# Two attention and two feed-forward layers on eight cores: ternary weights turned by DMA, bias tiles on ScalarE's queue, row sums moved, new orders

## The chip, the cores and the metric

One Trainium2 chip, all 8 cores, one row of the batch on each, no traffic between cores. The metric is the time of one execution in device microseconds, that of the slowest core, median of the runs.

## The reference, cut to what matters

`x` is (8, 512, 256), the context (8, 64, 256). Four residual steps follow each other, each on a layer norm of x:

```python
x = x + xattn0(ln(x), ctx)      # 16 heads of 16, softmax(q k + bias[rel. position]) v, then @ wo
x = x + moe(ln(x))              # 8 experts, top 1: gate * (x @ expert_w[i] + expert_b[i])
x = x + xattn1(ln(x), ctx)      # with biases, scores / 4
x = x + ffn(ln(x))
# ffn, dims 256 -> 1024 -> 256:
bit(x, w) = x @ (clip(round(w / s), -1, 1) * s).T,   s = mean(|w|) of a row of w
h = bit(x, w_fc) + gate * (x @ v.T @ fast_b.T @ u.T)
y = bit(relu(h) ** 2, w_proj)
```

## The kernel before, in words

Each core works on 512 tokens in two chunks of 256 (`c` = 0 and 1), two tiles of 128 tokens each. Every engine runs its own list of pieces, written out in `PROGRAMS`; a piece `name/chunk` is a function on each engine that takes part in it, and the engines wait for each other by semaphores. `HOMES` names the PSUM banks of each piece (8 banks), and a piece on TensorE waits until the one before it in its bank is freed. An engine does its list strictly in that order: a piece that waits holds all behind it. `WARM` puts matmuls on zeros ahead of some pieces.

Names of pieces, for the layers l = 0 and 1: `n0a`..`n3b` norms (DVE, with the inverse root on POOL), `x0`..`x3` transposes of the normalised x, `q` queries, `ka`/`kb` keys, `va` values, `m` scores in bf16 for the row maxima, `t` their transpose, `s` the scores and exponentials, `w` and `d` the sums and their transpose, `v` weighted values, `r` the inverses turned, `o` the output and residual. Experts: `es`, `et` sums of absolute values on ScalarE (L630), `a0`, `g0`, `f0` a power-of-two scale, `we0`..`we3` high part on ScalarE (L637), low part on DVE (L837), `g` router, `h` and `b` the chosen bias, `ea`/`eb` an expert pair for either token tile, `e0`..`e3` the gated sums. Feed-forward: `st` the row sums of |w| (ScalarE L669 and L673, the scales on DVE), `yf`, `yg`, `yw`, `yx` the rounding on ScalarE (L682), `tf`, `tg`, `tw`, `tx` subtraction and clipping to -1, 0, 1 on DVE (L1021, L1022), `ub` the side matrix on POOL, `l` the side product, `c0`..`c3` hidden blocks, `pa`, `pb`, `ya`, `yb` the outputs.

Both ternary matrices are made with their output rows on the partitions, but the matmuls want the contracted index there. So TensorE turns them: `tf` 16 transposes of the first matrix (L1372), `tw` 16 of the second (L1385), `tu` 8 of the side matrix (L1393), into PSUM; ScalarE copies them into SBUF, five copies of 128x1024 (L690, L696, L700).

The position bias of layer 0 is made of "lines": TensorE multiplies one-hot rows with the table (L1128), ScalarE copies the 48 lines of 224 (L623), SP stores them in HBM (`bl`, L410), waits until they have landed, and reads them back with overlapping access patterns as `bmax` for the maxima (`bm`, L418: two DMAs in pieces of 128 bytes, 2,560 of them) and `bst` for the scores (`bt`, L425: two DMAs in pieces of 320 bytes, 3,072). Only chunk 1 needs them: `m0/1` and `s0/1` (L1229). All loads but the constants and the table are in SP's queue too (L405), in this order: x in two chunks, wq0, expert weights (2 MB), wk0, context, side weights, `bl`, w_proj (1 MB), w_fc (1 MB), `bm`, values and output weights of layer 0, `bt`, then wk and wq of layer 1, expert bias, values and output weights of layer 1, biases.

Of the kernel before, what the change touches and what calls it, by code (L numbers as in the profile page):

```python
# [248 lines left out]
def xattn_ffn(nc, x, ctxT, wq0, wk0, wkq1, wvo, rel, ew, eb3r, bvo, wfc, wp, u, vfb, con, out):  # L249
    es = ExitStack()  # L250
    with es:
# [146 lines left out]
        def _(sp):  # L398
# [9 lines left out]
            def lines_out(c):  # L408
                sp.wait_ge(lines_ready, 1)
                sp.dma_start(ld, lines[:]).then_inc(lines_stored, 16)  # L410

            def bias_keys(c):

                sp.wait_ge(lines_stored, 16)
                sp.wait_ge(zeroed, 1)
                for tile, rows in enumerate((P, TB - P)):
                    src = bass.AP(ld.tensor, tile * P, [[1, rows], [NL, H], [1, S]])
                    sp.dma_start(bmax[0:rows, tile].rearrange("p (h s) -> p h s", h=H), src).then_inc(bmax_loaded, 16)  # L418

            def bias_tokens(c):  # L420

                sp.wait_ge(lines_stored, 16)
                for half in range(2):
                    src = bass.AP(ld.tensor, half * NL, [[1, S], [2 * NL, 3 * NP], [1, TB]])
                    sp.dma_start(bst[half * S:(half + 1) * S].rearrange("p a n t -> p (a n) t"), src).then_inc(bst_loaded, 16)  # L425
# [124 lines left out]
        def _(act):  # L550
# [135 lines left out]
            def ternary_in_copy(c):  # L686
                for k in range(KT):
                    at = place("tf", c, k)
                    act.wait_ge(at.ready, at.turn)
                    act.activation(tfc[:, k], at.psum[:].bitcast(BF16), ACT.Copy).then_inc(at.freed, 1)  # L690

            def ternary_out_copy(c):
                for k in range(KT):
                    at = place("tw", c, k)
                    act.wait_ge(at.ready, at.turn)
                    act.activation(flat(tpj[:, k * FT // 2:(k + 1) * FT // 2]), at.psum[:].bitcast(BF16), ACT.Copy).then_inc(at.freed, 1)  # L696

            def side_out_copy(c):
                act.wait_ge(place("tu", c).ready, place("tu", c).turn)
                act.activation(u3[:], place("tu", c).psum[:].bitcast(BF16), ACT.Copy).then_inc(place("tu", c).freed, 1)  # L700

# [4 lines left out]
            def hidden(j):  # L706
# [21 lines left out]
                yw=rounded(wp_s, spjr, wp_rounded, 0, 1), yx=rounded(wp_s, spjr, wp_rounded, 1, 1), tf=ternary_in_copy, tw=ternary_out_copy, tu=side_out_copy, l=high_t,  # L728
# [353 lines left out]
        def _(pe):  # L1082
# [281 lines left out]
            def ternary_in(c):  # L1364
                free("tf", c)
                keep_warm("tf", c)
                pe.wait_ge(tfn_ready, FT)
                for k in range(KT):
                    at = place("tf", c, k)
                    free("tf", c, k)  # L1370
                    for m in range(FT):
                        last = pe.transpose(at.psum[:].bitcast(BF16)[:, m * P:(m + 1) * P], tfn[:, m, k * P:(k + 1) * P], identb[:])  # L1372
                    last.then_inc(at.ready, 1)

            def ternary_out(c):
                free("tw", c)
                keep_warm("tw", c)
                pe.wait_ge(tpn_ready, KT)
                for half in range(KT):
                    into = place("tw", c, half)  # L1380
# [139 lines left out]
```

## Time and profile before

| | |
|---|---|
| time of the runs | 127.72 and 128.19 us, median 127.96 |
| the profiled execution | 127.55 us; span 125.8 us on the slowest core |
| spans of the cores | 122.6 to 125.8 us |
| busy in the span | TensorE 100.0 us, DVE 87.8, ScalarE 70.6, POOL 46.8 |
| loads | 8.82 MB read from HBM |

The span goes from the first to the last instruction. Busy time says how full an engine is; the idle time ahead of an instruction and what released it say why. Engines: PE is TensorE, PEld its weight loads, ACT is ScalarE, SPq the sync engine that issues DMAs.

### The profile page before, as it was taken

How to read it: one execution, taken by the hardware profiler on the slowest of the kernel's cores; microseconds unless marked ns; L12 is line 12 of the kernel's file. 1: busy time of each engine (PE TensorE's matmuls, PEld its weight loads, DVE VectorE, ACT ScalarE, POOL GpSimd, SP SyncE). 2: the span in 40 equal slices, each digit the busy share in tenths (PEclk: the TensorE clock that was granted, in tenths of full speed). 3: DMA queues.
4: the chain of work that ended last, by engine and by line, in shares of the span. 5: the costliest groups of instructions: out<-in, count | busy, mean ns of one | idle time of the engine just before them, and what ended most of it. 6: DMA issues, size and time to landing. Idle time of an engine off the chain costs nothing. (4 is left out here: it accounts for less than half of the span.)

```text
span 125.8 us, 2242 instructions; the slowest of 8 cores (122.6 to 125.8 us)
## 1 busy us (share of the span) xinstructions
PE 100.0 (80%) x773; PEld 63.6 (51%) x773; DVE 87.8 (70%) x226; ACT 70.6 (56%) x144; POOL 46.8 (37%) x70
## 2 busy tenths in 40 slices
PE   0018986677769698999998999779989998898990
PEld 0007572233346565545443457355466676787960
DVE  1294048978560367996989999977697794399873
ACT  4023497997820947558745107427784385898600
POOL 8322006000029520209709680104920604488630
PEclk9999999999967999999999999999999999999998
DMA  3899898788890000000000000000000000000022
GB/s 68 258 351 301 311 331 240 135 155 160 202 275 35 3 5 0 0 0 0 0 0 5 0 0 3 3 0 0 5 0 5 0 0 0 5 0 0 0 83 83
DMA packets 8478, 9.50 MB, mean 76 GB/s; under 512 B 6124, under 2 KB 7060, under 8 KB 8084
## 3 DMA queue, kind: packets, MB, share of 16 engines
q1 hardware_dynamic: 8276, 9.11, 26.1%
q10 hardware_dynamic: 192, 0.26, 1.0%
q8 instruction: 6, 0.10, 0.3%
q14 instruction: 4, 0.03, 0.1%
HBM read 8.82 MB, written 0.55 MB: 75 GB/s over the span
## 5 line engine op out<-in xcount | busy, mean ns | idle before, releaser
L462 POOL TENSOR_TENSOR rstd<-ve,neghalf 128x2 f32<-128x2 f32 x8 | 5.7, 714 | 29.3 <-DVE ve L856 29.3
L540 POOL TENSOR_TENSOR ew_s<-prob 128x512 f32<-128x512 f32 x7 | 8.7, 1237 | 3.2 <-ACT prob L712 3.0
L1054 DVE TENSOR_TENSOR ewl<-ew_s,ewh 128x512 f16<-128x512 f32 x8 | 9.4, 1223 | 0.1
L595 ACT ACTIVATE prob<-ps_r 128x512 f32<-128x512 f32 x8 | 4.6, 601 | 6.9 <-PE ps_r L1231 6.9
L1224 PE MATMUL ps_r<-q,kd 32*128 32x256 f32 x32 | 5.7, 472 | 3.0 <-issue 2.3
L863 DVE TENSOR_SCALAR xn<-x,mv,rstd 128x256 f32<-128x256 f32 x16 | 6.7, 462 | 1.3 <-POOL rstd L462 1.1
L472 POOL TENSOR_TENSOR kb<-kraw,con_s 128x512 bf16<-128x512 f32 x4 | 4.1, 1044 | 8.7 <-DVE kd L767 8.7
L1128 PE MATMUL ps_r<-ohb,relp 32*48 32x224 bf16 x1 | 0.3, 348 | 8.3 <-DVE relp L752 8.3
L893 DVE TENSOR_REDUCE mx<-ps_r 128x8 bf16<-128x512 f32 x10 | 6.4, 681 | 0.4 <-PE ps_r L1097 0.4
L518 POOL CAST ebp<-eb_s 24x256 bf16<-24x256 f32 x1 | 0.4, 387 | 16.0 <-DMA eb_s<-eb 16.0
L850 DVE BATCH_NORM_STATS2 st<-x 128x6 f32<-128x256 f32 x8 | 3.0, 414 | 4.7 <-DMA x<-x 4.4
L1097 PE MATMUL ps_r<-wvo_s,att 128*128 128x256 f32 x20 | 5.2, 390 | 1.3 <-issue 0.8
L912 DVE TENSOR_TENSOR att<-ps_r,num 128x512 f32<-128x512 f32 x3 | 2.1, 692 | 4.6 <-PE ps_r L1288 4.5
L718 ACT ACTIVATE ewh<-prob 128x512 f16<-128x512 f32 x8 | 5.0, 631 | 0.2
L565 ACT ACTIVATE xT<-ps_r 128x512 f32<-128x512 f32 x2 | 1.2, 597 | 7.0 <-PE ps_r L1154 7.0
L489 POOL TENSOR_TENSOR x<-x,num 128x512 f32<-128x512 f32 x2 | 2.6, 1282 | 6.6 <-ACT att L656 6.6
L837 DVE SCALAR_TENSOR_TENSOR ewl<-ew_s,sc,ewh 128x1024 f16<-128x1024 f32 x4 | 4.9, 1256 | 0.0
L630 ACT ACTIVATE ewl<-ew_s 128x2048 f16<-128x2048 f32 x2 | 3.8, 1910 | 2.0 <-DMA ew_s<-ew 2.0
L1224 PEld LDWEIGHTS ps_r<-q,kd 32*128 32x128 f32 x32 | 2.9, 220 | 4.0 <-issue 3.9
L1097 PEld LDWEIGHTS ps_r<-wvo_s,att 128*128 128x128 f32 x20 | 3.6, 189 | 2.2 <-issue 1.2
L637 ACT ACTIVATE ewh<-ew_s,sc 128x1024 f16<-128x1024 f32 x4 | 4.6, 1146 | 0.0
L1097 PE MATMUL ps_r<-ewh,xh 128*128 128x512 f16 x12 | 4.6, 380 | 0.0
(401 smaller groups left out, 357.6 us busy)
## 6 DMA issues: line engine op xcount, KB each, us to landing
ew_s<-ew SPq DMA_DIRECT2D x1, 2048.0 KB, 12.3
wp_s<-wp SPq DMA_DIRECT2D x1, 1024.0 KB, 9.4
wfc_s<-wfc SPq DMA_DIRECT2D x1, 1024.0 KB, 12.1
wvo_s<-wvo SPq DMA_DIRECT2D x2, 512.0 KB, 6.5
bst<-bias_lines SPq DMA_DIRECT2D x2, 480.0 KB, 11.0
x<-x SPq DMA_DIRECT2D x2, 256.0 KB, 5.5
wkq_s<-wkq SPq DMA_DIRECT2D x1, 512.0 KB, 11.8
out<-x SPq DMA_DIRECT2D x4, 128.0 KB, 1.8
```

The lines of the kernel that those rows point to most:

```text
L462: pool.tensor_tensor(rstd[n][:, tiles(c)], ve[n][:, tiles(c)], neghalf[:, tiles(c)], ALU.pow).then_inc(ln_rstd[n], 1)
L472: pool.tensor_tensor(kb[l][:, m].rearrange("p (h s) -> p h s", s=S), bc(kraw[l][:, m], 1, 2 * PJ), bc(c_s["hmask"], 2, S), ALU.mult).then_ ...
L540: pool.tensor_tensor(sq[:, ms, cols(c)], relu[:, ms, cols(c)], relu[:, ms, cols(c)], ALU.mult).then_inc(sq_ready[j][c], 1)
L595: act.activation(prob[l][:].rearrange("p (m j) t -> p j m t", m=KT)[:, j, :, cols(c)], at.psum[:].rearrange("p (m t) -> p m t", m=KT), ACT ...
L637: act.activation(ewh[:, :, EP[ep]], ew_s[:, :, EP[ep]], ACT.Copy, scale=sc[:, G_MOE, C_EW:C_EW + 1]).then_inc(ewh_ready, 1)
L718: act.activation(rh[:, ms, cols(c)], relu[:, ms, cols(c)], ACT.Square).then_inc(rh_ready[j][c], 1)
L837: dve.scalar_tensor_tensor(ewl[:, :, EP[ep]], ew_s[:, :, EP[ep]], sc[:, G_MOE, C_EW:C_EW + 1], ewh[:, :, EP[ep]], ALU.mult, ALU.subtract). ...
L863: dve.tensor_scalar(xn[n][:, i], xs[n][:, i], mv[n][:, i, 0:1], rstd[n][:, i:i + 1], ALU.subtract, ALU.mult).then_inc(xn_ready[n], 1)
L893: dve.tensor_reduce(mx[l][:, first_tile(c) + i].rearrange("p (j r) -> p j r", j=PJ)[:, :, 2 * m:2 * m + 2], at.psum[:].rearrange("p (j h s ...
L1054: dve.tensor_tensor(rl[:, ms, cols(c)], sq[:, ms, cols(c)], rh[:, ms, cols(c)], ALU.subtract).then_inc(rl_ready[j][c], 1)
L1097: last = pe.matmul(dst, lhsT, rhs, start=n == 0, stop=n == len(terms) - 1)
L1224: pe.matmul(dst[j], kd[l][ROW[j], m].rearrange("p c s -> p (c s)"), q32[l][ROW[j], m, cols(c)], start=True, stop=False)
```

## The change

- `tf`, `tg` (halves of the first matrix), `tw`, `tx` (halves of the second) and `tu` (side matrix) are turned by five transposing DMAs on SP's queue, SBUF to SBUF, 128x1024 of two bytes each. TensorE's 40 transposes and ScalarE's five copies are gone. The turned matrices have another layout, blocks of 128; the ternary values are kept in f16.
- `bl`, `bm` and `bt` are issued by ScalarE on its own queue, with its own waits.
- `st` on ScalarE goes from ahead of the chunk 0 scores to behind `x1/0`, ahead of `g/0`.
- All five orders, the banks and the idle matmuls are new.

```diff
     "sp": """
-        lx/0 lx/1 lq0/0 le/0 lk0/0 lc/0 ls/0 bl/0 lp/0 lf/0 bm/0 lv0/0 bt/0 lk1/0 lr/0 lv1/0 lb/0 ya/0 yb/0 ya/1 yb/1
+        lx/0 lx/1 lq0/0 lc/0 ls/0 lk0/0 le/0 lr/0 lk1/0 lv0/0 lf/0 lb/0 lv1/0 lp/0 tf/0 tu/0 tg/0 tw/0 tx/0 ya/0 ya/1
+        yb/0 yb/1
     "act": """
-        k0/0 bl/0 x0/0 x0/1 es/0 et/0 q0/0 q0/1 st/0 t0/0 we0/0 s0/0 we1/0 w0/0 t0/1 v0/0 we2/0 d0/0 s0/1 yf/0 w0/1 d0/1
-        v0/1 x1/0 yw/0 we3/0 g/0 e0/0 x1/1 e1/0 h/0 yg/0 g/1 e0/1 e1/1 h/1 x2/0 tf/0 q1/0 x2/1 t1/0 q1/1 s1/0 yx/0 w1/0
-        t1/1 v1/0 d1/0 s1/1 tu/0 w1/1 d1/1 v1/1 x3/0 tw/0 l/0 c0/0 x3/1 c1/0 l/1 c2/0 c3/0 c0/1 c1/1 c2/1 c3/1
+        k0/0 bl/0 bm/0 x0/0 bt/0 x0/1 q0/0 es/0 et/0 t0/0 q0/1 s0/0 w0/0 we0/0 t0/1 d0/0 v0/0 we1/0 we2/0 s0/1 w0/1
+        we3/0 d0/1 v0/1 x1/0 st/0 g/0 x1/1 e0/0 g/1 h/0 e1/0 e0/1 e1/1 yf/0 h/1 yg/0 x2/0 q1/0 yw/0 t1/0 yx/0 x2/1 s1/0
+        q1/1 w1/0 d1/0 v1/0 t1/1 s1/1 w1/1 d1/1 v1/1 x3/0 l/0 c0/0 x3/1 c1/0 c2/0 l/1 c3/0 c0/1 c1/1 c2/1 c3/1
     "dve": """
-        ...
+        k0/0 n0a/0 n0a/1 sa/0 n0b/0 n0b/1 ka0/0 q0/0 m0/0 a0/0 q0/1 g0/0 va0/0 m0/1 f0/0 d0/0 ka1/0 r0/0 we0/0 we1/0
+        we2/0 o0/0 n1a/0 d0/1 n1b/0 we3/0 r0/1 x1/0 o0/1 n1a/1 n1b/1 g/0 x1/1 st/0 a1/0 g/1 g1/0 b/0 e2/0 e3/0 n2a/0 b/1
+        n2b/0 e2/1 e3/1 n2a/1 m1/0 n2b/1 q1/0 f1/0 tf/0 va1/0 q1/1 d1/0 m1/1 r1/0 tw/0 tg/0 o1/0 n3a/0 d1/1 n3b/0 tx/0
+        r1/1 x3/0 o1/1 l/0 n3a/1 sr/0 n3b/1 x3/1 c0/0 l/1 c1/0 c2/0 c3/0 c0/1 c1/1 c2/1 c3/1 ya/0 yb/0 ya/1 yb/1
     "pe": """
-        bl/0 x0/0 x0/1 q0/0 sa/0 ka0/0 q0/1 g0/0 m0/0 f0/0 t0/0 m0/1 s0/0 va0/0 t0/1 g1/0 w0/0 v0/0 d0/0 s0/1 r0/0 o0/0
-        w0/1 ka1/0 d0/1 v0/1 r0/1 x1/0 o0/1 g/0 ea0/0 eb0/0 ea1/0 eb1/0 x1/1 eb2/0 h/0 g/1 ea2/0 b/0 ea0/1 ea3/0 eb0/1
-        ea1/1 eb1/1 eb3/0 h/1 ea2/1 b/1 eb2/1 ea3/1 eb3/1 tf/0 x2/0 va1/0 q1/0 x2/1 m1/0 q1/1 f1/0 t1/0 s1/0 m1/1 sr/0
-        w1/0 t1/1 v1/0 d1/0 s1/1 r1/0 tu/0 o1/0 w1/1 v1/1 d1/1 tw/0 r1/1 x3/0 o1/1 l/0 c0/0 c1/0 x3/1 c2/0 l/1 c3/0 c0/1
-        c1/1 pb/0 c2/1 c3/1 yb/0 pa/0 ya/0 pa/1 pb/1 ya/1 yb/1
+        bl/0 sa/0 x0/0 x0/1 ka0/0 q0/0 m0/0 q0/1 t0/0 va0/0 s0/0 g0/0 m0/1 w0/0 f0/0 d0/0 ka1/0 t0/1 v0/0 r0/0 s0/1 o0/0
+        w0/1 d0/1 v0/1 x1/0 r0/1 o0/1 eb0/0 ea2/0 g/0 ea0/0 x1/1 ea1/0 eb1/0 g/1 ea0/1 h/0 eb0/1 ea1/1 g1/0 eb2/0 b/0
+        eb1/1 ea3/0 eb3/0 h/1 ea2/1 b/1 ea3/1 eb2/1 x2/0 eb3/1 q1/0 m1/0 va1/0 t1/0 f1/0 x2/1 s1/0 q1/1 w1/0 d1/0 m1/1
+        v1/0 r1/0 t1/1 s1/1 o1/0 w1/1 d1/1 v1/1 r1/1 x3/0 o1/1 l/0 sr/0 c0/0 c1/0 x3/1 c2/0 c3/0 l/1 c0/1 c1/1 c2/1 c3/1
+        pb/0 pa/0 yb/0 pa/1 ya/0 ya/1 pb/1 yb/1
 @@ on sync (SP)
+            def turned(tern, n, done, into, turned_, half):
+                def piece(c):
+                    part = slice(half * n, (half + 1) * n)
+                    sp.wait_ge(done, (half + 1) * n)
+                    sp.dma_start(into[:, half * FT:(half + 1) * FT], flat(tern[:, part]), transpose=True).then_inc(turned_, 16)
+                return piece
+            def side_out(c):
+                sp.wait_ge(ubig_ready, 1)
+                sp.dma_start(u3[:].rearrange("p (m f) -> p m f", m=FT), flat(ubig[:]), transpose=True).then_inc(u3_turned, 16)
 @@ on scalar (ACT)
                 act.wait_ge(lines_ready, 1)
                 act.sem_inc(place("bl", c).freed, 1)
+                act.dma_start(ld, lines[:]).then_inc(lines_stored, 16)
+            def bias_keys(c):
+                act.wait_ge(lines_stored, 16)
+                act.wait_ge(zeroed, 1)
+                ...
+                    act.dma_start(bmax[0:rows, tile].rearrange("p (h s) -> p h s", h=H), src).then_inc(bmax_loaded, 16)
+            def bias_tokens(c):
+                act.wait_ge(lines_stored, 16)
+                ...
+                    act.dma_start(bst[half * S:(half + 1) * S].rearrange("p a n t -> p (a n) t"), src).then_inc(bst_loaded, 16)
 @@ on tensor (PE)
-                        for k in range(KT):
-                            pe.wait_ge(place("tf", 0, k).freed, place("tf", 0, k).turn)
-                        pe.wait_ge(place("tu", 0).freed, place("tu", 0).turn)
+                        pe.wait_ge(tfc_turned, 16 * KT)
+                        pe.wait_ge(u3_turned, 16)
 ...
-                        pe.matmul(at.psum[:, 0:D], rh[:, m, cs_], tpj[:, m], start=m == 0, stop=False)
+                        pe.matmul(at.psum[:, 0:D].rearrange("p (k d) -> p k d", k=KT), rh[:, m, cs_], tpj[:, m::FT], start=m == 0, stop=False)
```

## Rows read from the trace of the kernel before

**Rows 1.** Windows: stretch, length, busy us by engine (instructions), clock, DMA share, GB/s.
```profile
core 4: us, PE busy (x) PEld busy (x) DVE busy (x) ACT busy (x) POOL busy (x), PEclk, DMA share, GB/s
10.00:15.00 5.00, 5.00 (x16) 3.67 (x15) 0.73 (x2) 1.75 (x3) 0.20 (x1) 1.00 0.92 294
...
30.00:35.00 5.00, 3.07 (x41) 1.49 (x37) 3.23 (x7) 4.55 (x9) 0.00 (x0) 1.00 0.94 210
35.00:40.00 5.00, 4.30 (x40) 2.98 (x41) 1.77 (x4) 0.50 (x1) 2.67 (x6) 0.66 0.55 175
...
60.00:65.00 5.00, 5.00 (x25) 2.16 (x24) 4.62 (x15) 2.99 (x10) 2.25 (x2) 1.00 0.00 0
```

**Rows 2.** Timeline of SP's queue: start, length of the issue, instruction.
```profile
9.10 0.32 SPq L410 DMA_DIRECT2D bias_lines<-lines  x1
...
16.47 5.29 SPq L418 DMA_DIRECT2D bmax<-bias_lines  x2
...
22.34 2.55 SPq L425 DMA_DIRECT2D bst<-bias_lines  x2
```

**Rows 3.** DMA issues: count, KB each, median us from issue to landing.
```profile
bst<-bias_lines SPq DMA_DIRECT2D x2, 480.0 KB, 11.0
...
out<-x SPq DMA_DIRECT2D x4, 128.0 KB, 1.8
...
bmax<-bias_lines SPq DMA_DIRECT2D x1, 256.0 KB, 7.2
...
bias_lines<-lines SPq DMA_DIRECT2D x1, 21.0 KB, 7.4
```

**Rows 4.** Timeline of TensorE: start, length, instruction, idle time before it.
```profile
27.79 0.45 PE L1224 MATMUL ps_r<-q,kd 32*128 32x256 f32 x1 [0.26 <-issue]
...
35.70 0.71 PE L1224 MATMUL ps_r<-q,kd 32*128 32x256 f32 x2 [2.04 <-issue]
...
36.80 0.98 PE L1229 MATMUL ps_r<-bst,identb 128*128 128x160 bf16 x6
...
51.31 0.38 PE L1097 MATMUL ps_pj<-ewh,xh 128*128 128x512 f16 x1
```

**Rows 5.** Timeline of ScalarE in the first attention, columns as in rows 4.
```profile
14.45 1.91 ACT L630 ACTIVATE ewl<-ew_s 128x2048 f16<-128x2048 f32 x1 [2.00 <-DMA ew_s<-ew]
...
18.52 0.60 ACT L575 ACTIVATE qb<-ps_r 128x512 bf16<-128x512 f32 x1
...
20.32 1.05 ACT L669 ACTIVATE tfn<-wp_s 128x1024 bf16<-128x1024 f32 x1
...
26.99 0.39 ACT L586 ACTIVATE mT<-ps_at 128x256 bf16<-128x256 bf16 x1
...
40.75 1.08 ACT L595 ACTIVATE prob<-ps_r 128x512 f32<-128x512 f32 x2 [5.25 <-PE ps_r L1231]
```

**Rows 6.** Chain of waits that ended last, 73 to 105 us: start, length, what.
```profile
73.63 1.29 PE ps_r L1097 x6
74.93 0.45 PE ps_r L1372 x8
...
77.28 1.94 PE ps_r L1097 x8
...
93.04 0.70 DVE att L912
...
98.19 0.45 PE ps_r L1385 x8
...
98.65 0.62 PE ps_r L1385 x8
...
104.41 0.28 PE ps_r L1432
```

**Rows 7.** Timeline of ScalarE, first and last of the five copies of turned matrices.
```profile
76.79 1.02 ACT L690 ACTIVATE tfc<-ps_r 128x1024 f16<-128x1024 bf16 x1
...
101.00 1.93 ACT L696 ACTIVATE tpj<-ps_r 128x1024 f16<-128x1024 bf16 x2
```

More of the change, by code:

```diff
@@ L99 @@
 RING = ["r0", "r1", "r2", "r3"]
-WARM = {"f0/0": 5, "ka0/0": 1}
+WARM = {"f1/0": 1, "sa/0": 3, "x0/0": 6}
 BANKS = ["tp", "at", "pj", "nd"] + RING
@@ L334, in xattn_ffn @@
         magic = sb("magic", [P, 1])
-        tfn, tpn = sb("tfn", [P, FT, D], BF16), sb("tpn", [P, KT, F], BF16)
-        tfc, tpj = sb("tfc", [P, KT, F], F16), sb("tpj", [P, FT, D], F16)
+        tfn, tpn = sb("tfn", [P, FT, D], F16), sb("tpn", [P, KT, F], F16)
+        tfc, tpj = sb("tfc", [P, FT * KT, P], F16), sb("tpj", [P, KT * FT, P], F16)
         dg, srow = sb("dg", [P, KT, P]), sb("srow", [P, D])
@@ L375, in xattn_ffn @@
         un_ready, ubig_ready, a3_ready = (sem(n) for n in ("un_ready", "ubig_ready", "a3_ready"))
+        tfc_turned, tpj_turned, u3_turned = (sem(n) for n in ("tfc_turned", "tpj_turned", "u3_turned"))
         t3h_ready = sem("t3h_ready")
@@ L406, in load @@
                 return piece
[L408 to L425, printed above, removed]
+            def turned(tern, n, done, into, turned_, half):
[7 more added lines that the diff above has]
+                sp.dma_start(u3[:].rearrange("p (m f) -> p m f", m=FT), flat(ubig[:]), transpose=True).then_inc(u3_turned, 16)
             def store(ii):
@@ L440, in _ @@
                 lp=load(ld_wp, (wp_s[:], wp)), lf=load(ld_fc, (wfc_s[:], wfc)), ls=load(ld_side, (u_s[:], u), (vfb_s[:], vfb)),
-                bl=lines_out, bm=bias_keys, bt=bias_tokens, ya=store(0), yb=store(1)))
+                tf=turned(tfn, FT // 2, tfn_ready, tfc, tfc_turned, 0),
+                tg=turned(tfn, FT // 2, tfn_ready, tfc, tfc_turned, 1), tw=turned(tpn, 1, tpn_ready, tpj, tpj_turned, 0),
+                tx=turned(tpn, 1, tpn_ready, tpj, tpj_turned, 1), tu=side_out,
+                ya=store(0), yb=store(1)))
             sp.wait_ge(stored, 16 * TT)
@@ L625, in line_copy @@
                 act.sem_inc(place("bl", c).freed, 1)
+                act.dma_start(ld, lines[:]).then_inc(lines_stored, 16)
+            def bias_keys(c):
+                act.wait_ge(lines_stored, 16)
+                act.wait_ge(zeroed, 1)
+                for tile, rows in enumerate((P, TB - P)):
+                    src = bass.AP(ld.tensor, tile * P, [[1, rows], [NL, H], [1, S]])
+                    act.dma_start(bmax[0:rows, tile].rearrange("p (h s) -> p h s", h=H), src).then_inc(bmax_loaded, 16)
+            def bias_tokens(c):
+                act.wait_ge(lines_stored, 16)
+                for half in range(2):
+                    src = bass.AP(ld.tensor, half * NL, [[1, S], [2 * NL, 3 * NP], [1, TB]])
+                    act.dma_start(bst[half * S:(half + 1) * S].rearrange("p a n t -> p (a n) t"), src).then_inc(bst_loaded, 16)
             def expert_sums(k):
@@ L684, in rounded @@
                 return piece
-            def ternary_in_copy(c):
-                for k in range(KT):
[L688 to L700, printed above, removed]
             def high_t(c):
@@ L721, in _ @@
             run("act", dict(
-                k0=tables, bl=line_copy, q0=rounded_q(0), q1=rounded_q(1), t0=maxima(0), t1=maxima(1),
+                k0=tables, bl=line_copy, bm=bias_keys, bt=bias_tokens, q0=rounded_q(0), q1=rounded_q(1), t0=maxima(0), t1=maxima(1),
                 s0=probabilities(0), s1=probabilities(1),
@@ L727, in _ @@
                 st=row_sums, yf=rounded(wfc_s, sfcr, fc_rounded, 0, FT // 2), yg=rounded(wfc_s, sfcr, fc_rounded, 1, FT // 2),
[L728 removed]
+                yw=rounded(wp_s, spjr, wp_rounded, 0, 1), yx=rounded(wp_s, spjr, wp_rounded, 1, 1), l=high_t,
                 **{f"x{n}": high_x(n) for n in range(4)}, **{f"c{j}": hidden(j) for j in range(4)}))
@@ L993, in side_in @@
             def side_in(c):
+                dve.wait_ge(zeroed, 2)
                 dve.wait_ge(place("sa", c).ready, place("sa", c).turn)
@@ L1116, in piece @@
                     keep_warm(f"va{l}", c)
+                    pe.wait_ge(ld_ctx, 16)
                     pe.wait_ge(ld_wvo[l], 16)
@@ L1362, in side_in @@
                 last.then_inc(place("sa", c).ready, 1)
[L1364 to L1380, printed above, removed]
-                    free("tw", c, half)
-                    for m in range(half * FT // 2, (half + 1) * FT // 2):
-                        for k in range(KT):
-                            at = (m % (FT // 2)) * D + k * P
-                            last = pe.transpose(into.psum[:].bitcast(BF16)[:, at:at + P], tpn[:, k, m * P:(m + 1) * P], identb[:])
-                    last.then_inc(into.ready, 1)
-            def side_out(c):
-                free("tu", c)
-                keep_warm("tu", c)
-                pe.wait_ge(ubig_ready, 1)
-                for m in range(FT):
-                    last = pe.transpose(place("tu", c).psum[:].bitcast(BF16)[:, m * P:(m + 1) * P], ubig[:, m], identb[:])
-                last.then_inc(place("tu", c).ready, 1)
             def out_scales(c):
@@ L1420, in piece @@
                     if c == 0:
-                        for k in range(KT):
-                            pe.wait_ge(place("tf", 0, k).freed, place("tf", 0, k).turn)
-                        pe.wait_ge(place("tu", 0).freed, place("tu", 0).turn)
+                        pe.wait_ge(tfc_turned, 16 * KT)
+                        pe.wait_ge(u3_turned, 16)
                     for h in range(2):
@@ L1427, in piece @@
                         for k in range(KT):
-                            pe.matmul(dst, tfc[:, k, ms], xh[3][:, k, cols(c)], start=k == 0, stop=False)
-                            pe.matmul(dst, tfc[:, k, ms], xl[3][:, k, cols(c)], start=False, stop=False)
+                            pe.matmul(dst, tfc[:, m * KT + k], xh[3][:, k, cols(c)], start=k == 0, stop=False)
+                            pe.matmul(dst, tfc[:, m * KT + k], xl[3][:, k, cols(c)], start=False, stop=False)
                         if m == 0:
@@ L1443, in piece @@
                         if c == 0:
-                            for k in range(KT):
-                                pe.wait_ge(place("tw", 0, k).freed, place("tw", 0, k).turn)
+                            pe.wait_ge(tpj_turned, 16 * KT)
                     cs_ = slice((first_tile(c) + ii) * P, (first_tile(c) + ii + 1) * P)
@@ L1449, in piece @@
                             pe.wait_ge(rl_ready[m // 2][c], 1)
-                        pe.matmul(at.psum[:, 0:D], rh[:, m, cs_], tpj[:, m], start=m == 0, stop=False)
-                        last = pe.matmul(at.psum[:, 0:D], rl[:, m, cs_], tpj[:, m], start=False, stop=m == FT - 1)
+                        pe.matmul(at.psum[:, 0:D].rearrange("p (k d) -> p k d", k=KT), rh[:, m, cs_], tpj[:, m::FT], start=m == 0, stop=False)
+                        last = pe.matmul(at.psum[:, 0:D].rearrange("p (k d) -> p k d", k=KT), rl[:, m, cs_], tpj[:, m::FT], start=False, stop=m == FT - 1)
                     if ms[-1] == FT - 1:
@@ L1462, in _ @@
                 **{expert_piece(ep, ii): experts(ep, ii) for ep in range(4) for ii in range(I)},
-                sa=side_in, tf=ternary_in, tw=ternary_out, tu=side_out, sr=out_scales, l=side,
+                sa=side_in, sr=out_scales, l=side,
                 **{f"x{n}": transposed_x(n) for n in range(4)}, **{f"c{j}": hidden(j) for j in range(4)},
```

8 lines of the change are left out of this document (2 added, 6 removed), and 25 rows, old and new, of the table HOMES.

## The prediction

> **What bounds the kernel now.** I read the busy time by stages first. From about 50 us on TensorE is nearly full (5.00 of 5 us in 60 to 65), so there the time is TensorE's own work. Ahead of that it is not: 3.07 us busy in 30 to 35, and in 35 to 40 the granted clock is 0.66 [rows 1]. So the places to win are the first attention (under 50 us) and work that leaves TensorE after it.
>
> In the first attention TensorE's own rows name the wait. The scores of chunk 0 start at 27.79; those of chunk 1 only at 35.70 after 2.04 us of idleness, at half the pace, and their first matmuls with the bias tiles come at 36.80. The first expert product is at 51.31 [rows 4]. The order of the SP queue says why: the bias lines leave at 9.10, then 2 MB of ternary weights are issued ahead of the key bias (16.47, where the queue hangs for 5.29 us), and the token bias goes out at 22.34 [rows 2]. Its two halves take 11.0 us to land [rows 3], which is 33 to 36 us: the start of the chunk 1 scores. ScalarE is the other half of the story: it waits for the expert weights and sums them (14.45), which holds the first queries' copy back to 18.52; it does the row sums from 20.32, and only then, at 26.99, the maxima's copy that releases the chunk 0 scores; at 40.75 it has sat idle 5.25 us for the chunk 1 scores [rows 5].
>
> Last I read the chain of waits from 69 us: it runs along TensorE, through the ternary transposes and the queries of layer 1 (77.28), to the first hidden block at 104.41 [rows 6].
>
> **The sum, made against the profiled execution** (127.55 us, span 125.8; the median of the runs shown is 127.96, 0.4 us more).
>
> *Term A, the start of the experts.* ScalarE's stretch from 14.45 to 40.75 is 26.3 us. Out of it go the row sums, 26.99 - 20.32 = 6.7 us, and the wait for the bias tiles, 5.25 us [rows 5]: 11.9 us at most. Three things give some back. (1) The expert weights come later: 401 KB of keys' weights, context and side weights are put ahead of their 2 MB, and some 0.8 of the 1.28 MB of bias tiles now travels beside them; 1.2 MB at the 294 GB/s of 10 to 15 us [rows 1] is 4 us, taken whole: -4. In return context and keys land early, and the queries are copied before the expert sums and not behind them. (2) The expert scale is worked out behind the chunk 0 scores instead of ahead of them, and three of the high parts (128x1024, half of a sum's 1.91 us each [rows 5]) stand ahead of the chunk 1 exponentials on ScalarE: I take 1 us. (3) ScalarE now issues the lines, two key tiles and two token tiles, and waits itself for the lines' landing, with both copies of the normalised x, the first queries and everything else of the stage queued behind it. Bounds: the bare issue is under 1 us for all; at most it is what SP spent, 5.29 + 2.55 = 7.8 us [rows 2], and the 7.4 us landing of the lines [rows 3] on top. The lines landed behind 2.4 MB of other loads; on a queue of their own with only small transfers ahead the nearest row is the 128 KB store alone, 1.8 us [rows 3]. I take 3 us for the landing and 2 to 3 for the issues, about 5.5 us. But ScalarE was mostly idle ahead of the expert weights (1.75 of 5 us busy in 10 to 15 [rows 1]), so about 1 us of it reaches the end. Sum: 11.9 - 4 - 1 - 1 = 5.9, say **-6 us** (2 to 9). That DVE now does its bias tables ahead of the statistics is in the same cover. A part of the gain is TensorE's pace: the chunk 1 scores take 35.70 to 40.75 in a stretch with a mean granted clock of 0.66, so partly at 1.2 instead of 2.4 GHz [rows 1, 4], after the idle stretch; without it they are shorter.
>
> The Trainium skill ("DMA: Bandwidth & Descriptors", Rules for kernel authors) says that spreading DMAs over issuing engines does not help, since all run on the same 16 engines and interleave. By that rule the bias tiles get no bandwidth, only another place in the order; the sum above already counts no bandwidth. It speaks against the change as the 4 us by which the expert weights are late.
>
> *Term B, the expert stage.* From the first expert product to the queries of layer 1 is 77.28 - 51.31 = 26.0 us [rows 4, 6], nearly all TensorE work. Out of it go the transposes of the first ternary matrix, two groups of eight at 0.45 = 0.9 us [rows 6], and the values of layer 1, eight matmuls with 64 columns of weights (the queries' eight with 128 take 1.94 [rows 6], so about 1 us), which reappear behind the queries. Into it go ScalarE's 6.7 us of row sums, between x1/0 and the router's exponentials. They delay the gates, which free PSUM banks, and the transposed x of chunk 1. TensorE has five expert pieces of 1.29 us [rows 6] to put beside them, 6.5 us; the gated copy of ea0/0 must still free the bank of g/1. So I expect a stall of 1.5 to 2 us, at worst 5. Term B: -0.9 - 1.0 + 1.9 = **0** (-2 to +4). The eleven experts that follow are TensorE-bound as before.
>
> *Term C, the second attention.* Out: the 16 transposes of the second matrix, 0.45 + 0.62 = **-1.1 us** on the chain [rows 6]; the values of chunk 1 are put where they covered the reciprocals. The 8 side transposes stood beside the wait for DVE's att at 93.04 [rows 6] and are worth 0. In: the values of layer 1, **+1.0**. ScalarE loses five copies of 128x1024, 1.02 us the first and 1.93 us the last pair, 5.0 in all [rows 7]. One more rounding of 1,024 columns moves into this stage on ScalarE (a row sum over as many takes 1.05 us [rows 5]) and two ternary halves on DVE. They are queued ahead of copies which TensorE waits for. Orders in both chunks change; I give them nothing (-2 to +3), and take **-0.4** for the ScalarE copies that no longer stand ahead of the queries' copy and the hidden blocks.
>
> *The transposing DMAs.* Five of 256 KB, on SP behind each other: none is in the trace. Bounds for issue to landing: 1.8 us (128 KB alone) and 7.2 us (256 KB in 128-byte pieces, in a crowd) [rows 3]; the loads are over by 40 us, so I take 4 us. The last half of the first matrix is made ready just ahead of att of chunk 0, at 93 on the old time scale, and needed about 1 us ahead of 104.41 [rows 6]: a slack of some 10 us less the 1 us removed. The last half of the second is made about 7 us later and is needed after all eight hidden blocks, 9 us after the first. Landing in 4 us costs 0.
>
> The Trainium skill ("Advanced Engine Details and Errata", X-Bar Transpose (TRN2)) calls transposing DMAs as fast as plain ones. By its 350 GB/s one of these would be under 1 us of transfer; the sum would be unchanged, as 4 us are hidden too.
>
> *Term D, the tail.* The output matmuls read the second matrix as two blocks of 128 columns instead of one of 256. Two transposes of 128 columns cost 2 x 0.056 = 0.11 us [rows 6], no more than one of the 0.11 us matmuls now; so 0 (0 to 1 us over 64 matmuls). All hidden blocks now stand ahead of the outputs: 0 (-1 to +1).
>
> Sum: -6 + 0 - 1.1 + 1.0 - 0.4 = -6.5. 127.55 - 6.5 = **121.0 us**; against the median that is -5.4%. The forecast's own range is 117 to 124.5.
>
> **Rivals.**
>
> *R1, ScalarE is held by its own DMA queue.* For it: SP hung 5.29 us at the key tiles [rows 2], and here the same 2,560 pieces of 128 bytes and 3,072 of 320 go out from an engine with work behind. Against: SP's hang was behind 2 MB of ternary weights in its own queue, which is not so on ScalarE's. If landing and issue cost 7.4 + 7.8 = 15.2 us instead of 5.5, 9.7 us more, and half of it finds cover, A falls to -1: 126.0 us. Chance 0.12.
>
> *R2, the row sums become the bound of the expert stage.* If the wait for gates and banks costs all but 2 us of the 6.7, B is +3: 124.0 us. For it: they stand whole between two steps of the route. Against: five expert pieces lie beside them. Chance 0.12.
>
> *R3, the transposing DMAs end late (the slow side).* They sit one behind the other in SP's queue, and TensorE's first hidden block waits for three, its first output for all five. With T each and a first issue near 74 on the new scale, the third is done at 74 + 3T, and by 98 that is free for T under 8 if data is ready; the fifth, needed at 107, for T under 6.6. The lateness of the last is 5T - 33: over 9.1 us (130.1, slower by 2%) from T = 8.4 on. At T = 9, 1.8 us over the key tile's 7.2 [rows 3], it is 121 + 12 = 133 us. For it: pieces of two bytes regrouped, which no row shows. Against: nothing else is on the queues then. Chance 0.08.
>
> *R4, nothing changes:* the new orders in the second attention put back what the first gives (C at +4.5): 125.5 to 127. Chance 0.05.
>
> **How the numbers follow.** Forecast 0.63, R1 0.12, R2 0.12, R3 0.08, R4 0.05. About 2% is what a measurement of this kernel can tell from no change: under 125.4 is faster, over 130.5 slower. Faster: 0.62 of the forecast, 0.11 of R2, 0.04 of R1 = 0.77. Same: 0.08 of R1, 0.05 of R4, 0.01 of the others = 0.14. Slower: R3 and a rest, 0.09. The range leaves out R3 and the best end: 116.5 to 126.5.
>
> **What would show it.** Right: the chunk 1 scores start by 32 at full clock, no wait for the bias tiles; first expert product near 45; layer 1 queries near 71; no TensorE wait for SP's transposes; landings under 6 us. Wrong: ScalarE's DMA issues of several us each with x copies behind; TensorE idle over 3 us at g/1 or ea0/1; the first hidden or output matmul waiting for a DMA; an expert stage over 28 us.

## The result and the profile after

The changed kernel takes 138.82 us (median of 11 runs), the kernel before 128.1 us beside it: ratio 1.0825, 95% interval 1.0782 to 1.0868. It is 8% slower, where 121.0 us was forecast. The profiled execution took 137.91 us; the slowest core's span is 136.1 us.

I read the stages first. The windows of the changed kernel, columns as in [rows 1]:

```profile
core 4: us, PE busy (x) PEld busy (x) DVE busy (x) ACT busy (x) POOL busy (x), PEclk, DMA share, GB/s
...
15.00:20.00 5.00, 1.12 (x10) 0.98 (x9) 0.77 (x3) 0.00 (x0) 2.94 (x4) 0.84 0.97 332
20.00:25.00 5.00, 0.00 (x0) 0.00 (x0) 0.00 (x0) 0.00 (x0) 4.29 (x7) 0.50 0.97 317
25.00:30.00 5.00, 0.00 (x0) 0.00 (x0) 0.00 (x0) 1.16 (x2) 0.00 (x0) 0.50 0.75 204
30.00:35.00 5.00, 4.02 (x9) 2.66 (x10) 0.46 (x1) 1.13 (x3) 0.00 (x0) 0.50 0.63 118
```

From 20 to 30 us TensorE and DVE do nothing at all, with the DMA engines at 97% of their time in the first half. TensorE, which had been busy until 16, is then granted 0.50, the lower of its two levels, and still has that when it starts again. The waits on TensorE name who ended the hole, and ScalarE's timeline says what ScalarE did instead of its copies (ACTq is an issue of a DMA, with its length):

```profile
PE ps_tp L1095 <- ACT xT L562: 14.0, 1, 14.0
```

```profile
9.19 0.32 ACTq L623 DMA_DIRECT2D bias_lines<-lines  x1
16.87 9.19 ACTq L631 DMA_DIRECT2D bmax<-bias_lines  x2
26.11 0.60 ACT L562 ACTIVATE xT<-ps_r 128x512 f32<-128x512 f32 x1 [17.03 <-issue]
26.13 3.26 ACTq L638 DMA_DIRECT2D bst<-bias_lines  x2
29.44 0.60 ACT L562 ACTIVATE xT<-ps_tp 128x512 f32<-128x512 f32 x1 [2.73 <-issue]
33.91 0.60 ACT L572 ACTIVATE qb<-ps_tp 128x512 bf16<-128x512 f32 x1 [3.87 <-PE ps_tp L1095]
39.74 0.38 ACT L583 ACTIVATE mT<-ps_r 128x256 bf16<-128x256 bf16 x1 [1.32 <-PE ps_r L1200]
```

ScalarE stores the lines at 9.19 and waits for their landing until 16.87; the two issues of the key tiles then hold it for 9.19 us and those of the token tiles for 3.26 us. "Issue" as releaser of the copy at 26.11 (17.03 us) means that nothing else was waited for: TensorE had written the copy's data into PSUM from 13.50 to 14.56. The maxima's copy comes at 39.74, against 26.99 before [rows 5]. On TensorE the eight matmuls of the first queries take 3.78 us, and the first expert product is at 62.20 (51.31 before [rows 4]). The kernel before needs 3.75 us for the same eight, very early in its work and in a stretch with a granted 1.00 (second fence):

```profile
13.50 1.06 PE L1153 MATMUL ps_r<-con_s,xn 128*128 128x128 f32 x4
...
30.09 3.78 PE L1095 MATMUL ps_tp<-xT,wq_s 128*128 128x256 f32 x8 [13.97 <-ACT xT L562]
...
62.20 0.38 PE L1095 MATMUL ps_r<-ewh,xh 128*128 128x512 f16 x1
```

```profile
11.66 3.75 PE L1097 MATMUL ps_r<-xT,wq_s 128*128 128x256 f32 x8
```

The DMA issues (answering to [rows 3]) show that the transposing DMAs did well, 3.1 to 3.3 us from issue to landing, and that the lines did not land sooner on ScalarE's own queue than before (7.7 against 7.4 us):

```profile
bst<-bias_lines ACTq DMA_DIRECT2D x2, 480.0 KB, 9.4
...
bmax<-bias_lines ACTq DMA_DIRECT2D x1, 256.0 KB, 12.6
...
tfc<-tfn SPq DMA_TRANSPOSE x2, 3.2
tpj<-tpn SPq DMA_TRANSPOSE x2, 3.2
...
bias_lines<-lines ACTq DMA_DIRECT2D x1, 21.0 KB, 7.7
...
u<-ubig SPq DMA_TRANSPOSE x1, 3.1
```

### The profile page after: what moved, and what is told of

Read it like the earlier page. It is cut to its first block, busy times and chain, and to the rows that moved or that the text cites. A ratio compares the mean times of both kernels' runs of the same rounds, so it can differ in the third digit from the quotient of the medians.

```text
span 136.1 us, 2162 instructions; the slowest of 8 cores (134.1 to 136.1 us)
## 1 busy us (share of the span) xinstructions
PE 100.1 (74%) x737; PEld 62.8 (46%) x737; DVE 82.5 (61%) x226; ACT 65.7 (48%) x139; POOL 46.2 (34%) x70
## 3 DMA queue, kind: packets, MB, share of 16 engines
q1 hardware_dynamic: 7796, 9.09, 22.5%
## 4 chain that ended last, share of the span: by engine, by line
PE 56%; ACT 12%; DMA 10%; ACTq 9%; DVE 6%; issue 4%; DVEq 0%
PE ps_r L1095 12%; ACTq L631 7%; DMA bias_lines<-lines 6%; PE ps_nd L1095 5%; PE ps_at L1095 5%; DMA rel_s<-rel 4%; PE ps_tp L1095 4%; ACT prob L592 4%; PE ps_pj L1095 3%; DVE mx L890 3%; ACTq L638 2%; PE ps_r L1259 2%; PE ps_r L1246 2%; PE ps_r L1416 1%; PE ps_r L1415 1%
## 5 line engine op out<-in xcount | busy, mean ns | idle before, releaser
L1095 PE MATMUL ps_tp<-xT,wq_s 128*128 128x256 f32 x8 | 3.8, 654 | 14.0 <-ACT xT L562 14.0
L876 DVE COPY q<-ps_tp 128x512 f32<-128x512 f32 x1 | 0.7, 691 | 17.5 <-ACT qb L572 17.5
L1095 PEld LDWEIGHTS ps_tp<-xT,wq_s 128*128 128x128 f32 x8 | 2.5, 331 | 14.6 <-ACT xT L562 14.1
L1095 PE MATMUL ps_r<-ewh,xh 128*128 128x512 f16 x16 | 6.1, 380 | 0.0
L1095 PE MATMUL ps_r<-ewh,xl 128*128 128x512 f16 x16 | 6.1, 379 | 0.0
L1095 PE MATMUL ps_r<-ewl,xh 128*128 128x512 f16 x16 | 6.1, 379 | 0.0
L890 DVE TENSOR_REDUCE mx<-ps_r 128x8 bf16<-128x512 f32 x8 | 5.2, 684 | 0.8 <-PE ps_r L1095 0.8
L1394 PE MATMUL ps_r<-xh,tfc 128*128 128x256 f16 x20 | 4.9, 272 | 0.0
L1395 PE MATMUL ps_r<-xl,tfc 128*128 128x256 f16 x20 | 4.9, 273 | 0.0
L709 ACT ACTIVATE prob<-ps_r,cs 128x256 f32<-128x256 f32 x10 | 4.1, 465 | 1.4 <-PE ps_r L1398 1.4
L1095 PE MATMUL ps_r<-kb,qb 128*128 128x512 bf16 x8 | 3.1, 437 | 2.3 <-ACT qb L576 1.1
## 6 DMA issues: line engine op xcount, KB each, us to landing
wvo_s<-wvo SPq DMA_DIRECT2D x2, 512.0 KB, 16.7
```

The lines of the kernel that those rows point to most:

```text
L890: dve.tensor_reduce(mx[l][:, first_tile(c) + i].rearrange("p (j r) -> p j r", j=PJ)[:, :, 2 * m:2 * m + 2], at.psum[:].rearrange("p (j h s ...
L1095: last = pe.matmul(dst, lhsT, rhs, start=n == 0, stop=n == len(terms) - 1)
L1394: pe.matmul(dst, tfc[:, m * KT + k], xh[3][:, k, cols(c)], start=k == 0, stop=False)
```

## The experiments

Two theories. Q: ScalarE is held by its own DMA issues and its wait for the lines, and that is the whole loss. O: the new orders are slow in themselves. Ratios are to the kernel before, run on the same chip. Marks of the profiled executions in us, on their slowest core: first expert product, first queries of layer 1, first hidden block, and how long the two stages between them are. The hidden block is taken at its first matmul; the prediction's 104.41 is the side product inside it.

| kernel | time, ratio [95%] | expert | queries | hidden | stages |
|---|---|---|---|---|---|
| before | 128.1 | 51.3 | 77.2 | 103.3 | 25.9, 26.1 |
| changed | 138.82, 1.0825 [1.078, 1.087] | 62.2 | 86.0 | 114.6 | 23.8, 28.6 |
| e1 changed, bias on SP | 122.02, 0.9452 [0.936, 0.954] | 45.4 | 69.2 | 97.9 | 23.8, 28.7 |
| e12 the same again | 121.14, 0.9465 [0.943, 0.950] | 45.5 | 69.3 | 98.0 | 23.8, 28.7 |
| e2 before, bias on ScalarE | 142.11, 1.104 [1.096, 1.112] | 66.3 | 92.2 | 118.3 | 25.9, 26.1 |
| e3 before, turned by DMA | 129.14, 0.9985 [0.993, 1.004] | 51.7 | 77.4 | 105.2 | 25.7, 27.9 |
| e4 changed, loads held | 131.36, 1.0203 [1.012, 1.029] | 55.4 | 79.2 | 107.9 | 23.8, 28.7 |
| e5 changed, tiles behind queries | 134.37, 1.0524 [1.046, 1.059] | 58.1 | 81.9 | 110.5 | 23.8, 28.6 |
| e6 e1, row sums ahead | 134.42, 1.0505 [1.041, 1.060] | 59.1 | 83.0 | 111.7 | 23.9, 28.7 |
| e7 e1, transposes on TensorE | 124.31, 0.9731 [0.966, 0.981] | 45.6 | 69.4 | 101.1 | 23.8, 31.7 |
| e8 e1, earlier start | 121.40, 0.9508 [0.945, 0.957] | 45.5 | 69.3 | 97.9 | 23.8, 28.6 |
| e9 e6, values first | 129.82, 1.0133 [1.009, 1.018] | 53.8 | 77.6 | 106.3 | 23.8, 28.7 |
| e10 e1, tiles behind ternary | 128.04, 0.9982 [0.994, 1.003] | 52.2 | 76.0 | 104.7 | 23.8, 28.7 |
| e11 e8, lines ahead of experts | 125.08, 0.9745 [0.967, 0.982] | 48.8 | 72.6 | 101.2 | 23.8, 28.6 |

**e1, the bias back on SP.**

```diff
-  act: k0/0 bl/0 bm/0 x0/0 bt/0 x0/1 ...       (bl with the DMA, on ScalarE)
+  act: k0/0 bl/0 x0/0 x0/1 ...
-  sp:  lx/0 lx/1 lq0/0 lc/0 ls/0 lk0/0 le/0 lr/0 lk1/0 lv0/0 lf/0 lb/0 lv1/0 lp/0 tf/0 ...
+  sp:  lx/0 lx/1 lq0/0 lc/0 ls/0 lk0/0 le/0 bl/0 lr/0 lv0/0 lk1/0 bm/0 bt/0 lf/0 lb/0 lv1/0 lp/0 tf/0 ...
```

This changes two things at once: who issues the bias, and that 2.8 MB of loads (`lf lb lv1 lp`) now stand behind the tiles. e4 and e10 take them apart.

> The changed kernel with the bias lines and bias tiles issued by SP again (lines behind the expert weights, tiles behind the layer 1 keys' weights); the rest, orders and transposing DMAs, stays. Theory Q (ScalarE is held by its own DMA issues and by its wait for the lines; that is the whole loss): the copy of the normalised x of chunk 0 on ScalarE comes at about 14 us instead of 26.1, the first expert product near 47 instead of 62.4, and the time is 119 to 125 us. Rival O (the new orders are slow by themselves, row sums in the expert stage among them): 130 us or more, with the second part of the kernel longer than before's.

122.02 us, and 121.14 in the repetition. ScalarE's timeline, to be laid beside the one above:

```profile
14.45 0.60 ACT L581 ACTIVATE xT<-ps_r 128x512 f32<-128x512 f32 x1 [5.53 <-PE ps_r L1156]
...
17.83 0.60 ACT L591 ACTIVATE qb<-ps_tp 128x512 bf16<-128x512 f32 x1 [2.08 <-PE ps_tp L1098]
...
22.45 0.38 ACT L602 ACTIVATE mT<-ps_r 128x256 bf16<-128x256 bf16 x1
```

The copy is now released by TensorE, at 14.45 instead of 26.11, and the first expert product is 16.8 us earlier than in the changed kernel. Theory O falls. Of Q, the engine is confirmed by e2; "the whole loss" is not, as the table behind e10 shows. SP's queue spends less on the same issues, and no arithmetic stands behind them there:

```profile
17.10 2.60 SPq L431 DMA_DIRECT2D bmax<-bias_lines  x2
19.74 2.58 SPq L438 DMA_DIRECT2D bst<-bias_lines  x2
```

**e2, only the bias on ScalarE, in the kernel before.** `bl`, `bm`, `bt` leave SP's list; `bm/0` goes behind `bl/0`, `bt/0` behind `x0/0` on ScalarE.

> The kernel before with only the bias lines and tiles issued by ScalarE, at the same places of its order as in the changed kernel; nothing else changed. Theory Q: TensorE is idle for 10 us or more ahead of the first queries and the time is 136 to 142 us, at least as slow as the changed kernel. Rival O: 127 to 130 us.

142.11 us: this part alone costs 10%, with every other order of the computing engines as before. Here too the tiles are issued behind all of SP's loads.

```profile
15.66 10.43 ACTq L616 DMA_DIRECT2D bmax<-bias_lines  x2
26.14 0.60 ACT L547 ACTIVATE xT<-ps_at 128x512 f32<-128x512 f32 x1 [16.37 <-issue]
26.16 4.64 ACTq L623 DMA_DIRECT2D bst<-bias_lines  x2
```

**e4, is it the crowd on the DMA engines?**

```diff
+            def hold(c):
+                sp.wait_ge(bmax_loaded, 32)
+                sp.wait_ge(bst_loaded, 32)
-  sp: ... lk1/0 lv0/0 lf/0 lb/0 lv1/0 lp/0 ...
+  sp: ... lk1/0 lv0/0 hold/0 lf/0 lb/0 lv1/0 lp/0 ...
```

> The changed kernel, with SP holding the 3.8 MB of loads behind the values' weights of layer 0 until all bias tiles have landed; ScalarE still issues the bias. It tells why ScalarE's issues are long. Contention (its descriptors wait for the 16 DMA engines that SP's loads fill): the two issues of the key tiles take under 5 us together instead of 9.2, those of the token tiles under 2 instead of 3.3, and the time falls by 4 to 7 us to 131 to 135. Inherent (the issue costs by number of pieces, whoever else is on the engines): issues stay at 9 and 3 us and the time is 137 us or more.

(The loads held come to 2.8 MB, not 3.8.) What else is under way counts: the same issues take 4.30 and 1.71 us instead of 9.19 and 3.26, and the ratio falls from 1.0825 to 1.0203. The wait for the lines stays, 7.55 to 15.97, so it was not these 2.8 MB that the lines waited for.

```profile
7.55 0.32 ACTq L627 DMA_DIRECT2D bias_lines<-lines  x1
15.97 4.30 ACTq L635 DMA_DIRECT2D bmax<-bias_lines  x2
...
20.34 1.71 ACTq L642 DMA_DIRECT2D bst<-bias_lines  x2
```

**e5, the wait without the issues.** On ScalarE `bm/0 bt/0` stand behind `q0/0`.

> The changed kernel; ScalarE still issues the bias tiles, but behind its copies of the normalised x and of the first queries instead of around them. It parts the wait for the lines (7.7 us in the changed kernel) from the issues (9.2 and 3.3 us). If the wait and the place were the cost, the copies come at about 14 us, the wait ends before the issues begin, and the time is 120 to 125 us. If the issues hold ScalarE wherever they stand: the expert sums and the maxima's copy are held to about 29 us instead (22 in the run with the bias on SP), and the time is 127 to 133 us. This is what I expect.

134.37 us, a little over what I expected. The wait for the lines is now behind other work, but the issues take 8.48 and 4.22 us in this place too, and the expert sums, ahead of the maxima's copy, start at 29.28 (18.32 in e1):

```profile
16.49 8.48 ACTq L631 DMA_DIRECT2D bmax<-bias_lines  x2
25.01 4.22 ACTq L638 DMA_DIRECT2D bst<-bias_lines  x2
...
29.28 1.91 ACT L643 ACTIVATE ewl<-ew_s 128x2048 f16<-128x2048 f32 x1 [12.27 <-issue]
```

**e3, only the transposes by DMA, in the kernel before.** The pieces `tf`, `tw`, `tu` leave TensorE and ScalarE; SP gets `tf tg tu tw tx` behind its last load.

> The kernel before with only the two ternary matrices and the side matrix turned by transposing DMAs on SP; orders as before without the TensorE and ScalarE pieces. Theory Q together with the forecast's term for the transposes: 1 to 2 us faster than before (126 to 127 us), transposes land in 3 to 4 us and nobody waits for them. Rival D (the transposing DMAs or their bytes beside the vector engines cost as much as they free): 128 us or more.

0.9985: rival D is right about the time, but not about why. The transposes land in 3.1 us and nobody waits for them. The 16 transposes of the first matrix free 0.2 us of the expert stage (25.7 against 25.9), those of the second nothing: what TensorE frees is filled with the waits that the transposes had covered. The chain of waits, ahead of the inverses of chunk 1 where the 16 transposes stood:

```profile
98.04 0.38 PE ps_r L1280 x2
98.42 0.02 issue
98.45 0.38 DVE rd L905 x2
98.83 0.02 issue
98.85 0.64 ACT rdx L634
99.49 0.14 issue
99.62 0.63 PE ps_at L1291 x4
```

Sums turned, reciprocal, widening, and only then the matmuls at 99.62, where they also were with the transposes in between (they end at 99.27 there [rows 6]). The profiled core was also granted 0.66 in 100 to 105, and its stage is 27.9 long; the seven others kept 1.00 there, and theirs is 26.2 to 26.4.

**e7, the transposes back on TensorE, in the new orders.** `tu/0` behind `s1/1`, `tf/0` behind `d1/1`, `tw/0` behind `x3/0` on TensorE, the copies accordingly on ScalarE.

> The run with the bias on SP, with the 40 transposes on TensorE and the five copies on ScalarE put back into the new orders (behind s1/1, d1/1 and x3/0). In the old orders the DMA transposes gave nothing (ratio 0.9985). If that holds here too, this is within 1 us of the run with the bias on SP; if TensorE and ScalarE are full in the second attention under the new orders, it is 2 to 4 us slower.

124.31 us, ratio 0.9731 against 0.9452 and 0.9465 (and 0.9508 of e8, on the same chip): here they cost 2 to 3%, and all of it in the second attention (31.7 against 28.7 us). TensorE's work in that stage grows from 22.5 to 25.2 us. On the chain of waits stand more of ScalarE's copies, 3.7 us in these rows, than of TensorE's transposes, 0.9 us:

```profile
93.17 0.45 PE ps_at L1373 x8
93.62 0.45 PE ps_r L1373 x8
94.06 1.04 PE ps_r L1248 x16
...
95.13 0.60 ACT num L602
95.73 1.83 ACT tfc L689 x2
97.56 0.49 ACT xh L566
98.05 1.84 ACT tpj L695 x2
```

That holds for these places in the order; others were not tried.

**e10 and e6, e9: what makes e1 fast?** e10 changes only SP's loads: both ternary matrices ahead of the bias tiles again.

```diff
-  sp: ... bl/0 lr/0 lv0/0 lk1/0 bm/0 bt/0 lf/0 lb/0 lv1/0 lp/0
+  sp: ... bl/0 lr/0 lv0/0 lk1/0 lp/0 lf/0 bm/0 bt/0 lb/0 lv1/0
```

> The run with the bias on SP, only the loads changed: both ternary matrices and the keys' weights ahead of the bias tiles in SP's queue; row sums stay behind the first attention. It takes the bias tiles' part of the gain by itself. The token tiles land about 6 us later (36 us); TensorE waits for them ahead of the chunk 1 scores, first expert product at 49 to 51 instead of 45.4, time 4 to 6 us over that run. If the chunk 1 scores have cover, under 2 us.

128.04 us, ratio 0.9982: all of e1's gain is gone, with the row sums still behind. TensorE waits for both kinds of tiles. That is more than I expected; the key tiles' wait I had not counted. The profiled core was also granted 0.57 in 28 to 32, where e1 had 1.00.

```profile
PE ps_nd L1098 <- DMA bmax<-bias_lines: 3.8, 1, 3.8
PE ps_nd L1226 <- DMA bst<-bias_lines: 2.0, 1, 2.0
```

```profile
15.65 9.37 SPq L431 DMA_DIRECT2D bmax<-bias_lines  x2
```

With e1, e4 and the changed kernel this makes a square. First expert product in us, and the ratio:

| | big loads behind the tiles | big loads ahead |
|---|---|---|
| bias issued by SP | e1: 45.4, 0.945 | e10: 52.2, 0.998 |
| bias issued by ScalarE | e4: 55.4, 1.020 | changed: 62.2, 1.083 |

ScalarE as the issuer costs 10.0 us in either column; the loads ahead cost 6.8 us in either row. These are the slowest cores; the medians of the eight cores give 9 and 11 us, and 5 and 8. ("Ahead" is 2 MB in e10 and 2.8 MB in the changed kernel; e4 holds its loads until the tiles have landed.) So the 16.8 us between e1 and the changed kernel are not ScalarE's waiting alone: the late tiles are in them too.

e6 puts the row sums back as well (`st/0` behind `et/0` on ScalarE, loads in the order of before).

> The run with the bias on SP, with the row sums ahead of the chunk 0 scores again and the two ternary loads ahead of the bias tiles again, as before; all else stays new. The forecast took the move of the row sums and the earlier bias tiles to be its gain. If so, most of the gain is gone: first expert product at 50 or later instead of 45.4, time 4 to 7 us over that run. If the gain comes from the other orders, it is less than 2 us slower.

134.42 us, far over it, and the edit was not clean: the new TensorE order has the values' product ahead of the chunk 0 scores, and their weights were now behind 2 MB.

```profile
PE ps_pj L1098 <- DMA wvo_s<-wvo: 6.6, 1, 6.6
```

e9 is e6 with `lv0/0` ahead of both ternary loads.

> The run with the bias on SP, row sums ahead of the chunk 0 scores again and both ternary loads ahead of the bias tiles, but with the values' weights ahead of both, so that the 6.6 us wait of the earlier run for them is gone. If that wait made the earlier run slow: the maxima's copy still at 28 to 29 us, but the time falls to 126 to 130 us. If the row sums alone do it (copy and scores held to 29 us either way), it stays at 132 us or more.

129.82 us: the wait for the values was what made e6 so slow. Against e10 (0.9982) the ratio is 1.0133, so the row sums in front cost 1.5% more even where the bias tiles are late (e9 also has the layer 1 keys' weights behind the tiles). The maxima's copy is at 28.94 us (21.53 in e10). What they would cost alone, with early tiles, was not tried, since they need the 2 MB ahead of themselves.

**e8 and e11, attempts at a better version.** e8 takes e1, with `n0a/0` ahead of the bias tables on DVE, `x0/0` ahead of `sa/0` on TensorE, `q0/0` in bank `at`, 3 idle matmuls instead of 9. e11 takes e8 and the SP order `... lk0/0 lv0/0 lk1/0 lr/0 bl/0 le/0 bm/0 bt/0 ...`.

> The run with the bias on SP, with statistics of chunk 0 ahead of the bias tables on DVE, the x transposes ahead of the side product on TensorE, 3 idle matmuls instead of 9. The first scores then start 1.5 to 2 us earlier. As the token bias lands at about 30 us in that run and TensorE already waits 0.6 us for it, I expect at most 1 us of it at the end: 120.5 to 122 us on the scale of that run's 122.0. If the start were the bound, 120 or less.

> The early start, with SP's loads so ordered that the lines are stored ahead of the expert weights (lines land at about 12 us instead of 16.4), the key and token tiles right behind the expert weights. An attempt at a better version. Token tiles about 3 us earlier, expert weights about 2 us later; as the expert sums stand ahead of the maxima's copy on ScalarE, I expect no gain: 121 to 123 us. If the lines are what the stage waits for, 119 us.

e8 is 0.9508 [0.945, 0.957], not to be told from e1: the first expert product is where it was. e11 is slower, 0.9745, and at 125.08 us outside the 121 to 123 that I expected: its lines land in 5.0 us, but the expert sums start at 19.63 instead of 19.01, TensorE waits 2.0 us for the maxima's copy, and the profiled core is granted 0.50 in 26 to 30. The best version remains e1:

> The run with the bias on SP once more, on the same chip as the three others, so that they can be compared with it: ratio to the kernel before 0.94 to 0.955, as in its first run.

121.14 us, ratio 0.9465 [0.943, 0.950]: 5.4% faster than the kernel before, and ahead of the changed kernel too.

## Why the prediction was wrong

Term A failed, in its third item and in what hung on it; nothing else was of that size. "I take 3 us for the landing and 2 to 3 for the issues, about 5.5 us", of which "about 1 us ... reaches the end". Measured: 7.7 us for the landing and 9.19 + 3.26 = 12.5 us for the issues, 20.1 us in place of 5.5, and 10.0 us at the first expert product in place of 1. With it fell the subtraction of the wait for the bias tiles: they came late, behind the big loads, which is worth another 6.8 us. What the prediction named as a sign of being wrong, ScalarE's issues of several us with the copies of x behind, is what happened. The steps in it that were wrong:

- The landing was taken from the store at the end, 1.8 us, on the ground that the lines had a queue of their own. The nearest row was the lines' own 7.4 us [rows 3]. The DMA engines were busy 0.96 to 0.97 of their time in 10 to 25 us, and a queue of its own did not get the lines past that. The Trainium skill ("DMA: Bandwidth & Descriptors", Rules for kernel authors) says that all issuing engines share the same 16 DMA engines and interleave; the trace agrees in that the own queue brought nothing, 7.7 against 7.4 us. The forecast cited it for bandwidth and didn't draw the same conclusion for latency. What goes with the landing in these runs is the 2 MB of expert weights: wherever these are issued first, the lines land with them or up to 2.1 us later, at 15.6 to 17.5 us, on either queue (16.7 and 16.9 us in the changed kernel, 16.1 and 16.0 in e4). In e11, the one run with the weights behind the lines, they land at 13.3. Why is not shown.
- The issue was taken near its bare length ("under 1 us for all" stands in no row: the lines' issue alone is 0.32 us [rows 2], and there are five), because SP's 5.29 us had been "behind 2 MB of ternary weights in its own queue". e4 shows that the loads under way matter though another engine issued them: with 2.8 MB fewer of them 9.2 us become 4.3. e10, where SP issues again but behind 2 MB more, has 9.37 us for the same two. My upper bound, 7.8 us, was the duration at another load, and so no bound.
- The cover was counted as if ScalarE's idleness before the expert weights were free. But ScalarE was idle between copies for which TensorE waited; with them behind the issues, TensorE's whole stage moved, by 10.0 us against e10 and, with the late tiles, by 62.2 - 45.4 = 16.8 us against e1. In these are 3.78 - 1.99 = 1.8 us of the first queries, which stand behind the idle stretch at a granted 0.50 here and behind a busy TensorE at 1.00 in e1. As the kernel before and e2 took 3.75 and 3.69 us for them at a granted 1.00, the size can't be put down to the granted clock by these rows alone.

Rival R1 named this mechanism, with a chance of 0.12, and put 126.0 us on it: the landing of 7.4 was right there, the issues were 7.8 instead of 12.5, and "half of it finds cover" was wrong. It should have been the rival on the slow side.

With the bias on SP the rest of the sum can be read in e1.

- Term A, without its third item: 11.9 - 4 - 1 = 6.9 forecast, 51.3 - 45.4 = 5.9 measured. e10 shows that the bias tiles' place carries it: with late tiles all of it is gone. The row sums, which I had put first in the subtraction (6.7 us), are worth 53.8 - 52.2 = 1.6 us with late tiles (e9, e10); with early tiles they were not measured.
- Term B: 0 forecast, 23.8 against 25.9, so -2.1. TensorE is busy for all of the 23.8 us: what was taken out (0.9 and 1.0 us) is saved, and the stall of 1.9 us that I had put in isn't there (R2 falls).
- Term C: -0.5 forecast, 28.7 against 26.1, so +2.6, inside the bounds of -2 to +3. TensorE has no more work there than before (22.5 to 22.9 us on the cores, against 23.0) and is idle for about 6 us instead of 3.1, which the forecast had at nothing ("Orders in both chunks change; I give them nothing"). In it, the transposes' -0.9 and -1.1 were wrong for the old orders (e3: 0) and too small for the new ones with the copies (e7: 3.1 us to the first hidden block).
- Term D: 0 forecast, -1.1 measured.

The sum, -5.9 - 2.1 + 2.6 - 1.1 = -6.5, is exactly the -6.5 of the forecast, and e1 at 121.1 to 122.0 us is what was forecast for the changed kernel; with B, C and D each off by 1 to 3 us and A by 1, that is luck. R3 falls: T was taken as 4 us, and is 3.1 to 3.3 in the changed kernel and at most 5.3 in the other runs. R4, the new orders giving back what is gained, falls with e1.

## What to carry to other kernels

A transfer of thousands of small pieces, issued while megabytes were under way, held its issuer here for 2.5 to 10.4 us. Put such issues, and above all a wait for a landing, on an engine with nothing behind it, and move the transfer forward in that engine's order instead: here the two together are the difference between 8% slower and 5% faster, the engine being some 10 us of it and the place some 7. And before counting a removed operation as a gain, look at which wait it covered: the same 40 transposes and five copies were worth nothing in one order and 2 to 3% in another.
